# A two-layer decoder on one chip: two experts in F32R, context keys projected earlier, key masks on ScalarE, and a new order in the opening and the rotary attention

## The chip, the cores and the metric

The kernel runs on all 8 cores of one Trainium2 chip. Each core takes 4 of the 32 batches and computes them alone; nothing passes between cores. The metric is device time in microseconds (us) of the slowest core. PE is TensorE, DVE is VectorE, ACT is ScalarE, POOL is GpSimd, SP is SyncE, which issues most DMAs.

## The reference, cut to what matters

```python
# x, ctx: (32, 64, 128); 16 heads of 8; all float32
x = _layernorm(x + _L0_attn_ref(x, ...))            # A: linear attention, phi = elu + 1, not causal
x = _layernorm(x + _L0_xattn_ref(x, ctx, ctx, ...)) # B: causal softmax attention over ctx
x = _layernorm(x + _L0_ffn_ref(x, ...))             # C: 2 shared and 4 routed experts, top 2 of 4
x = _layernorm(x + _L1_attn_ref(x, ...))            # D: causal self attention, rotated q and k
x = _layernorm(x + _L1_xattn_ref(ctx, x, mask, ..)) # E: attention over ctx, relative bias, key mask
x = _layernorm(x + _L1_ffn_ref(x, ...))             # F: last of 8 experts, times its gate probability
return x
# A                                                 # C
kv = jnp.einsum('bshd,bshm->bhmd', pk, v)           rh = jax.nn.relu(einsum('bsd,edf->bsef', x, rw1) + rb1)
z = 1.0 / (jnp.einsum('bshd,bhd->bsh', pq,          eo = einsum('bsef,efo->bseo', rh, rw2) + rb2
           pk.sum(axis=1)) + 1e-06)                 # the two largest of softmax(x @ gate_w) weigh eo
```

## The kernel before

A core has 256 tokens, in two tiles (t = 0, 1) of 128, two batches each. The program is written by hand for each engine: each engine runs its own list in order, and semaphores alone tie the lists together. There is no scheduler; what stands earlier in an engine's list goes first, even if it waits.

**Opening and layer A (L285 to L366).** SP issues the loads in order: the turned input `xT_0`, one row of ones and biases (`row`, L287; it waits until POOL has zeroed all 900 columns, L1359), two parts of `pack_a`, the turned context, and so on; ACT issues the key and value weights (L743). PE first runs seven matmuls on zeros (`keep_busy`, L318, fill), then adds the bias rows of keys (L327) and values (L329), then the keys (L334), the values (L337) and the queries (L341). ACT takes exponential and relu of keys and queries. DVE copies the values (`v_ones`, L964), then forms `phi_k` (L969). PE makes the state (L350), DVE masks it (L983), PE applies it (`lin_out`, L358). Three fill matmuls stand between.

**Context.** `project_context` (L366, L369) projects keys, then values, of layer B's context, then of E's, behind `lin_out`. ACT copies B's keys (`kT_B`, L765). Layer B needs them once per head of each half, masked to that head's rows: 8 copies `k_heads_B`, of which ACT makes 3 (L769) and DVE 5 (L1045).

**A normalization** is `collect` (L1023), `variance` (L1027, and L1031 for POOL), `deviation` and `normalize` (L1038). The deviation is a power on POOL (L1303) for pairs of layer and tile in `BY_POWER`, or a logarithm and an exponential on ACT (L792, L794) for those in `BY_LOG`. Tiles 0 and 1 of layer A are both in `BY_POWER`.

**Attention (B, D, E).** `turn_x` (L375) turns a tile, ACT copies it (`take_xT`, L798), PE projects, adds causal masks as two bf16 matmuls of 512 columns (`masks`, L380) and the scores (L441). DVE takes row maxima (L1083) and shifts (L1097), ACT exponentials (L827), PE turns the probabilities (L455), ACT and DVE copy them, PE multiplies with the values (L482). In PE's list the scores of layer B's tile 0 stand behind the turning of tile 1.

**Layer C.** A hidden step is a matmul of a 128-column block of an expert's first weights with the tokens: `hidden_half` (L593) for one tile, `hidden` (L602) for both tiles at once, 256 columns. `hidden` does blocks 8 to 19, that is the routed experts 2, 3 and 4 of the list of six, and in the same step two output matmuls (L618) for each tile's earlier block. ACT applies relu (L867). All of it is float32. DVE runs the gate in steps, adds the bias sum (`b_sum`, L1201) and sums outputs (L1206, L1211). POOL adds the key mask to E's bias table meanwhile (`rel_keys`, L1354).

**Layer D.** For each tile t and kind i (0: keys, 1: queries) `open_rotated` (L423) puts the bias into a bank, `project_rotated` (L400) adds the projection and its turned copy, DVE multiplies by cosine and sine (`rope_products`, L1064, L1071) and adds (`rope_sum`, L1078). ACT masks keys for 4 heads (`mask_keys`, L819), POOL for 4 (L1345); PE projects values (L408), ACT copies them (L759).

The lines that set the order in the opening and in D, on PE and DVE:

```python
            keep_busy(ps_s[1][1], 3)
            for t in range(T):
                lin_out(t)
            project_context(0, "B")
...
            mask_keys_B(KEYS_B_DVE[0:1])
            normalize(0, 0, y_A[:, 0, :])
            mask_keys_B(KEYS_B_DVE[1:2])
            normalize(0, 1, y_A[:, 1, :])
            mask_keys_B(KEYS_B_DVE[2:])
...
                    maximum(lay, t)
                    if lay is LAYER_D and t == 0:
                        rope_sum(1, 1)
```

Of the kernel before, what the change touches and what calls it, by code (L numbers as in the profile page):

```python
# [9 lines left out]
ALU = mybir.AluOpType  # L10
# [24 lines left out]
BY_LOG = ((1, 0), (2, 0), (3, 0), (3, 1), (5, 1))  # L35
BY_POWER = ((0, 0), (0, 1), (1, 1), (2, 1), (4, 0), (4, 1), (5, 0))
# [3 lines left out]
START_FILL = 7  # L40
# [6 lines left out]
KEYS_ACT = 4  # L47
KEYS_B_ACT, KEYS_B_DVE = range(0, 3), range(3, 8)


def _columns(widths):
# [23 lines left out]
    ("D_bq", D), ("D_bk", D), ("D_bq_turned", D), ("D_bk_turned", D)])  # L75

# [28 lines left out]
def build(nc, x, xT_in, ctxT_in, pack_a, pack_b, pack_c, rows, w_experts, b2_rows, rel_table, key_mask, out):  # L105
    with ExitStack() as ctx:
# [70 lines left out]
        base_e = sb("base_e", [P, T, NR])  # L177
        minus_mean, gate_centred, turned_y = sb("minus_mean", [P, P]), sb("gate_centred", [P, NR]), sb("turned_y", [P, P])
# [11 lines left out]
        def names(*which):  # L190
            return [sem(f"s_{n}") for n in which]

        s_pa_first, s_pa_q, s_pa, s_pb, s_pc, s_rows, s_pb_first, s_x_in, s_xT_in, s_ctx_in, s_mask_in, s_out = names(
            "pa_first", "pa_q", "pa", "pb", "pc", "rows", "pb_first", "x_in", "xT_in", "ctx_in", "mask_in", "out")
        s_w_in = [sem(f"s_w_in{e}") for e in range(EXPERTS)]
        s_b2_in = sem("s_b2_in")
        s_nothing, s_row_zero, s_zeros, s_minus_half, s_const, s_base_e = names(
            "nothing", "row_zero", "zeros", "minus_half", "const", "base_e")
# [5 lines left out]
        s_context_mm, s_kT, s_vB, s_vE = names("context_mm", "kT", "vB", "vE")  # L204
# [17 lines left out]
        s_sum_F = sem("s_sum_F")  # L222
        s_minus_mean, s_centred_mm, s_centred, s_turned_sum_mm, s_turned_sum = names(
# [44 lines left out]
        SHARED_SUM = NE + 2  # L268
        SUMS = SHARED_SUM + NE

# [13 lines left out]
        def _(sp):  # L284
            sp.dma_start(xT_0[:], xT_in).then_inc(s_xT_in, 16)  # L285
            sp.wait_ge(s_row_zero, 1)
            sp.dma_start(row[0:1, :], rows).then_inc(s_rows, 16)  # L287
            sp.dma_start(pa[:, FIRST_A:SECOND_A], pack_a[:, FIRST_A:SECOND_A]).then_inc(s_pa_q, 16)
            sp.dma_start(pa[:, SECOND_A:], pack_a[:, SECOND_A:]).then_inc(s_pa, 16)
            sp.dma_start(ctxT[:], ctxT_in).then_inc(s_ctx_in, 16)  # L290
# [23 lines left out]
        def _(pe):  # L314
# [6 lines left out]
            def lin_project():  # L321
# [3 lines left out]
                pe.wait_ge(s_rows, 16)  # L325
                for t in range(T):
                    pe.matmul(ps_t[t][:, 0:D], ones, R("bkv_lin")[:, 0:D], start=True, stop=False)  # L327
                for t in range(T):
                    pe.matmul(ps_s[1][0][:, t * D:(t + 1) * D], ones, R("bkv_lin")[:, D:], start=t == 0, stop=False,  # L329
                              skip_group_check=True)  # L330
# [5 lines left out]
                for t in range(T):  # L336
                    mm = pe.matmul(ps_s[1][0][:, t * D:(t + 1) * D], xT_0[:, tok(t)], A("wkv_lin")[:, D:], start=False,  # L337
                                   stop=True, skip_group_check=True)
# [23 lines left out]
            def project_context(i, n):  # L362
# [3 lines left out]
                pe.matmul(ps_s[1][i][:, N:2 * N], W(f"{n}_wk"), ctxT[:], start=True, stop=True)  # L366
# [325 lines left out]
            keep_busy(ps_s[1][1], 3)  # L692
            for t in range(T):
                lin_out(t)
            project_context(0, "B")
            project_context(1, "E")
# [45 lines left out]
        def _(act):  # L742
# [20 lines left out]
            def take_context():  # L763
                act.wait_ge(s_context_mm, 1)
                act.activation(kT["B"][:], ps_s[1][0][:, N:2 * N], ACT.Identity, bias=W("B_bk")).then_inc(s_kT, 1)  # L765
                act.wait_ge(s_pa, 16)
                act.wait_ge(s_kT, 1)
                for i in KEYS_B_ACT:
# [725 lines left out]
```

## Time and profile before

| what | us |
|---|---|
| median of 2 runs | 89.1 (88.99 to 89.2) |
| the profiled execution | 90.09 |
| span of its slowest core, number 7 | 88.2 |
| spans of the other cores | 85.8 to 88.0 |
| mean granted TensorE clock of core 7, share of full | 1.000 |

The profile is one execution on its slowest core. A span runs from the core's first to its last instruction; the profiled execution's own time is 1.9 us longer. Busy PE time is not PE at its peak, since matmuls are pipelined and their ends are modelled. A float32 matmul shows as two records.

### The profile page before, as it was taken

The page shows a single profiled execution, that of the slowest core. Times are in us where ns is not written, and L with a number is a line of the kernel's source. Part 1 is how long each engine was busy: PE and PEld are TensorE (multiplying, and loading weights), DVE is VectorE, ACT ScalarE, POOL GpSimd, SP SyncE. Part 2 cuts the span into 40 slices and gives each one's busy share as a digit, 9 for nine tenths or more (in the row PEclk, how much of TensorE's full clock was granted, in tenths as well). Part 3 has the DMA queues.
Part 4 walks back from the last instruction along what each step waited for, and adds up shares of the span by engine and source line. Part 5 has one row for each costly group of instructions (what it writes and reads, how often), then busy time and mean ns, then how long its engine had stood idle before and what let it go on. Part 6 is the DMA issues. An engine that isn't in the chain of part 4 may idle for free.

```text
span 88.2 us, 1896 instructions; the slowest of 8 cores (85.8 to 88.2 us)
## 1 busy us (share of the span) xinstructions
PE 77.2 (88%) x697; PEld 59.0 (67%) x697; DVE 53.0 (60%) x163; ACT 50.0 (57%) x132; POOL 24.2 (27%) x33
## 2 busy tenths in 40 slices
PE   6998996979967999999999898979998899989910
PEld 2595463327856999999999797417884347979900
DVE  0204899798833107089123477599864998756770
ACT  4115066559346466855554716768948279837670
POOL 7410247100002694000000024789000000118920
PEclk9999999999999999999999999999999999999999
DMA  1799899999993000000000000000000000000002
GB/s 36 136 207 253 272 273 309 323 299 296 243 214 99 11 0 0 4 0 0 0 7 0 0 0 0 0 0 7 0 0 0 0 0 7 0 0 0 0 0 60
DMA packets 3193, 6.74 MB, mean 76 GB/s; under 512 B 369, under 2 KB 1777, under 8 KB 3186
## 3 DMA queue, kind: packets, MB, share of 16 engines
q1 hardware_dynamic: 2898, 6.44, 27.1%
q10 hardware_dynamic: 288, 0.20, 0.7%
q8 instruction: 5, 0.08, 0.5%
q14 instruction: 2, 0.02, 0.1%
HBM read 6.50 MB, written 0.13 MB: 75 GB/s over the span
## 4 chain that ended last, share of the span: by engine, by line
PE 61%; DVE 22%; ACT 6%; issue 4%; POOL 3%; ACTq 0%; POOLq 0%; DVEq 0%
PE ps_s L441 7%; PE ps_s L618 7%; PE ps_s L593 6%; PE ps_s L602 6%; DVE row_max L1083 6%; PE ps_s L318 4%; PE ps_m L618 4%; PE ps_m L482 4%; DVE shifted L1097 2%; PE ps_t L455 2%; ACT probs L827 2%; PE ps_m L493 2%; PE ps_t L618 2%; POOL g_exp L1320 2%; DVE x_new L1038 2%
## 5 line engine op out<-in xcount | busy, mean ns | idle before, releaser
L867 ACT ACTIVATE shifted<-ps_s,pc 128x128 f32<-128x128 f32 (+1 forms) x44 | 16.6, 395 | 10.5 <-PE ps_s L593 5.9
L1303 POOL TENSOR_TENSOR rstd<-var_eps,minus_half 128x1 f32<-128x1 f32 x7 | 4.1, 584 | 50.4 <-DVE var_eps L1031 50.3
L593 PE MATMUL ps_s<-xT,w_ff 128*128 128x128 f32 x64 | 11.6, 281 | 0.7 <-issue 0.7
L593 PEld LDWEIGHTS ps_s<-xT,w_ff 128*128 128x128 f32 x64 | 9.1, 192 | 1.1 <-issue 0.9
L618 PE MATMUL ps_s<-w_ff,shifted 128*128 128x128 f32 x48 | 8.7, 282 | 0.0
L1083 DVE TENSOR_REDUCE row_max<-ps_s 128x16 f32<-128x1024 f32 x6 | 7.3, 1223 | 1.9 <-PE ps_s L441 1.7
L1097 DVE TENSOR_TENSOR shifted<-ps_s,row_max 128x512 f32<-128x512 f32 x12 | 7.7, 685 | 0.2
L618 PEld LDWEIGHTS ps_s<-w_ff,shifted 128*128 128x128 f32 x48 | 7.2, 191 | 0.3
L602 PE MATMUL ps_s<-xT,w_ff 128*128 128x256 f32 x24 | 7.2, 380 | 0.0
L827 ACT ACTIVATE probs<-shifted 128x512 f32<-128x512 f32 x9 | 5.5, 631 | 2.6 <-DVE shifted L1097 2.5
L455 PEld LDWEIGHTS ps_t<-pa,probs 128*128 128x128 f32 x36 | 3.8, 140 | 4.3 <-ACT probs L827 4.0
L455 PE MATMUL ps_t<-pa,probs 128*128 128x128 f32 x36 | 5.7, 286 | 1.0 <-ACT probs L827 0.6
L441 PE MATMUL ps_s<-k_heads_B,qT 64*64 64x512 f32 x32 | 4.8, 610 | 0.8 <-DVE k_heads_B L1045 0.5
L618 PE MATMUL ps_t<-w_ff,shifted 128*128 128x128 f32 x32 | 5.2, 289 | 0.3 <-ACT shifted L867 0.3
L618 PEld LDWEIGHTS ps_m<-w_ff,shifted 128*128 128x128 f32 x32 | 4.8, 191 | 0.4
L1354 POOL TENSOR_TENSOR rel_keys<-rel,key_neg 128x1024 f32<-128x1024 f32 x2 | 4.7, 2352 | 1.0 <-DMA rel<-in_rel_table 1.0
L618 PE MATMUL ps_m<-w_ff,shifted 128*128 128x128 f32 x32 | 4.9, 274 | 0.0
L318 PE MATMUL ps_s<-nothing 128*128 128x512 bf16 x10 | 4.0, 556 | 0.9 <-POOL nothing L1358 0.9
L618 PEld LDWEIGHTS ps_t<-w_ff,shifted 128*128 128x128 f32 x32 | 4.3, 190 | 0.7 <-ACT shifted L867 0.6
L846 ACT COPY probsT<-ps_t 128x512 f32<-128x512 f32 x6 | 3.5, 586 | 0.5 <-PE ps_t L455 0.2
L1336 POOL TENSOR_TENSOR k_heads_B<-kT_E,pa 128x2048 f32<-128x2048 f32 x1 | 3.6, 3632 | 0.4 <-DVE qkT L1078 0.4
L1038 DVE TENSOR_SCALAR x_new<-ps_m,mean_var,rstd 128x128 f32<-128x128 f32 x6 | 2.4, 408 | 2.1 <-ACT rstd L794 1.3
(199 smaller groups left out, 160.9 us busy)
## 6 DMA issues: line engine op xcount, KB each, us to landing
w_ff<-in_w_experts SPq DMA_DIRECT2D x7, 512.0 KB, 12.6
pc<-in_pack_c SPq DMA_DIRECT2D x1, 606.0 KB, 10.1
rel<-in_rel_table SPq DMA_DIRECT2D x2, 256.0 KB, 16.3
b<-in_b_rows SPq DMA_DIRECT2D x1, 448.0 KB, 17.0
pb<-in_pack_b SPq DMA_DIRECT2D x1, 289.5 KB, 4.7
pa<-in_pack_a SPq DMA_DIRECT2D x1, 140.0 KB, 2.9
pb<-in_pack_b SPq DMA_DIRECT2D x1, 128.5 KB, 3.7
xT<-in_xT SPq DMA_DIRECT2D x1, 128.0 KB, 2.5
```

The costliest lines, as they stand in the source:

```text
L318: pe.matmul(bank_[:], nothing[:].broadcast_to([P, P]), nothing[:].broadcast_to([P, 512]), start=True, stop=True)
L441: mm = pe.matmul(ps_s[t][half][batch(b), :], q[rows_, batch(b)], k_heads[lay.name][rows_, t * BT + b, :, :], start=False, stop=True, skip_ ...
L455: mm = pe.transpose(ps_t[half][:, i * P:(i + 1) * P], probs[:, t, first:first + 2, :], ident)
L593: pe.matmul(h_bank[(mine - 1) % 3][:, tok(t)], w1(expert(f, j), j % FB), xT[:, 1 + 3 * f, tok(t)], start=True, stop=True).then_inc(s_mm1, 1)
L602: pe.matmul(h_bank[(step(0, j) - 1) % 3][:, 0:N], w1(e, j % FB), xT[:, 1, :], start=True, stop=True)\
L618: pe.matmul(acc_bank[group][t][:, t * D:(t + 1) * D], h[:, (f * C_BLOCKS + j) % RING, tok(t)], w2(e, j % FB), start=first and f == 0 and ( ...
L827: act.activation(probs[:, t, some, :], shifted[:, t, some, :], ACT.Exp, scale=HD**-0.5 if lay is not LAYER_E else 1.0).then_inc(s_exp, 1)
L867: act.activation(h[:, k % RING, some], bank_[:, some], ACT.Relu if f == 0 else ACT.Gelu, bias=W("C_b1" if f == 0 else "F_b1")[:, j:j + 1]) ...
L1038: dve.tensor_scalar(x_new[:, n, t, :], y, mean_var[:, t, 0:1], rstd[:, t, :], ALU.subtract, ALU.mult)\
L1083: dve.tensor_reduce(row_max[:, t, :], ps_s_tile[t][:].rearrange("p (h k) -> p h k", k=S), AX.X, ALU.max)\
L1097: dve.tensor_tensor(shifted[:, t, some, :], ps_s[t][half][:].rearrange("p (h k) -> p h k", k=S), row_max[:, t, some].unsqueeze(2).broadcas ...
L1354: pool.tensor_tensor(rel_keys[:, t, :, :], rel[:], key_neg[:, t, :].unsqueeze(1).broadcast_to([P, H, S]), ALU.add)\
```

## The change

1. SP: the row's first 384 columns (ones, A's biases) are zeroed by DVE's first instruction and loaded by a transfer of their own; the rest follows after `pack_a`.
2. PE, opening: six fill matmuls for seven; the value biases go behind the values. DVE forms `phi_k` ahead of the copy of the values.
3. B's context keys are projected between the state and `lin_out`, the values behind it; two of three fill matmuls there go. ACT then makes 6 of the 8 masked copies, around the deviation of layer A's tile 0, which moves to ACT. DVE makes 2, and its list does all of tile 0's normalization that it can before tile 1's.
4. Layer C: for the list's experts 3 and 4, DVE splits first weights and tokens into a rounded part (`w_hi`, `x_hi`, type F32R) and the rest (`w_lo`, `x_lo`); `hidden` then runs three F32R matmuls for one float32 matmul. POOL's `rel_keys` wait for the last split.
5. Layer D: the masks of tile 0 and both bias openings of tile 1 stand ahead of the turning of tile 1; three of ACT's masks of tile 0 stand ahead of its copy of tile 1; DVE makes both products of tile 1, then the sum of the queries, then of the keys, all ahead of the row maximum.

```diff
-BY_LOG = ((1, 0), (2, 0), (3, 0), (3, 1), (5, 1))
-BY_POWER = ((0, 0), (0, 1), (1, 1), (2, 1), (4, 0), (4, 1), (5, 0))
+BY_LOG = ((0, 0), (1, 0), (2, 0), (3, 0), (3, 1), (5, 1))
+BY_POWER = ((0, 1), (1, 1), (2, 1), (4, 0), (4, 1), (5, 0))
...
-START_FILL = 7
+START_FILL = 6
...
-KEYS_ACT = 4
-KEYS_B_ACT, KEYS_B_DVE = range(0, 3), range(3, 8)
+KEYS_ACT, MASK_SPLIT = 4, 3
+KEYS_B_ACT, KEYS_B_DVE = range(0, 6), range(6, 8)
...
+        SPLIT = (NS + 1, NS + 2)
...
-            sp.wait_ge(s_row_zero, 1)
-            sp.dma_start(row[0:1, :], rows).then_inc(s_rows, 16)
+            sp.wait_ge(s_row_first_zero, 1)
+            sp.dma_start(row[0:1, 0:FIRST_ROW], rows[:, 0:FIRST_ROW]).then_inc(s_rows_first, 16)
...
+                if n == "B":
+                    pe.wait_ge(s_v_lin, 1)
+                pe.matmul(ps_s[1][i][:, N:2 * N], W(f"{n}_wk"), ctxT[:], start=True, stop=True)\
+                    .then_inc(s_context_keys, 1)
+
+            def project_context_values(i, n):
+
+                if n == "B":
+                    pe.wait_ge(s_kT, 1)
...
+                if e in SPLIT:
+                    n, block_ = SPLIT.index(e), slice(j % FB * P, (j % FB + 1) * P)
+                    to = h_bank[(step(0, j) - 1) % 3][:, 0:N]
+                    pe.wait_ge(s_w_lo, n + 1)
+                    pe.wait_ge(s_x_lo, T)
+                    pe.matmul(to, w_hi[:, n, block_], x_hi[:], start=True, stop=False)
+                    pe.matmul(to, w_lo[:, n, block_], x_hi[:], start=False, stop=False)
+                    pe.matmul(to, w_hi[:, n, block_], x_lo[:], start=False, stop=True).then_inc(s_mm1, 1)
+                    return
...
+            masks(LAYER_D, 0)
             open_rotated(1, 0)
+            open_rotated(1, 1)
             turn_x(2, 1)
-            open_rotated(1, 1)
             project_rotated(1, 0)
             project_rotated(1, 1)
-            masks(LAYER_D, 0)
...
+            mask_keys_B(KEYS_B_ACT[0:3])
+            deviation(0, 0)
+            mask_keys_B(KEYS_B_ACT[3:5])
             take_xT(0, 0)
+            mask_keys_B(KEYS_B_ACT[5:])
             take_q(LAYER_B, 0)
...
             take_xT(2, 0)
+            mask_keys(0, range(0, MASK_SPLIT))
             take_xT(2, 1)
-            for t in range(T):
-                mask_keys(t)
+            mask_keys(0, range(MASK_SPLIT, KEYS_ACT))
+            mask_keys(1, range(0, KEYS_ACT))
...
+            def split_weight(e):
+                n = SPLIT.index(e)
+                dve.wait_ge(s_w_in[e], 16)
+                dve.tensor_copy(w_hi[:, n, :], w_ff[:, e, 0:F]).then_inc(s_w_hi, 1)
+                dve.wait_ge(s_w_hi, n + 1)
+                dve.tensor_tensor(w_lo[:, n, :], w_ff[:, e, 0:F], w_hi[:, n, :].bitcast(F32), ALU.subtract)\
+                    .then_inc(s_w_lo, 1)
...
             attention_body(LAYER_B)
+            for e in SPLIT:
+                split_weight(e)
+            for t in range(T):
+                split_input(t)
...
             rope_products(1, 0)
+            rope_products(1, 1)
+            rope_sum(1, 1)
             rope_sum(1, 0)
-            rope_products(1, 1)
...
+                pool.wait_ge(s_x_lo, T)
                 pool.wait_ge(s_key_neg, 1)
```

`split_input` does for `x_hi` and `x_lo` of one tile, once its turned copy is there, what `split_weight` does for the weights.

DVE in the opening of before, from the residual of layer A's tile 0 (`y_A`) to the copy of layer B's values:

```order
L1009 TENSOR_TENSOR y_A<-heads,x_in 128x128
L1003 TENSOR_TENSOR heads<-ps_m,den_inv 128x128
L1023 BN_STATS stats<-y_A 128x6
L1009 TENSOR_TENSOR y_A<-heads,x_in 128x128
L1027 BN_AGGR mean_var<-stats 128x2
L1031 TENSOR_SCALAR var_eps<-mean_var 128x1
L1023 BN_STATS stats<-y_A 128x6
L1027 BN_AGGR mean_var<-stats 128x2
L1031 TENSOR_SCALAR var_eps<-mean_var 128x1
L1045 TENSOR_SCALAR k_heads_B<-kT_B,pa 128x4x64
L1038 TENSOR_SCALAR x_new<-y_A,mean_var,rstd 128x128
```

The same place in the changed kernel:

```order
L1044 TENSOR_TENSOR y_A<-heads,x_in 128x128
L1058 BN_STATS stats<-y_A 128x6
L1062 BN_AGGR mean_var<-stats 128x2
L1038 TENSOR_TENSOR heads<-ps_m,den_inv 128x128
L1044 TENSOR_TENSOR y_A<-heads,x_in 128x128
L1073 TENSOR_SCALAR x_new<-y_A,mean_var,rstd 128x128
L1058 BN_STATS stats<-y_A 128x6
L1062 BN_AGGR mean_var<-stats 128x2
L1066 TENSOR_SCALAR var_eps<-mean_var 128x1
L1080 TENSOR_SCALAR k_heads_B<-kT_B,pa 128x4x64 x2
L1073 TENSOR_SCALAR x_new<-y_A,mean_var,rstd 128x128
L1090 COPY v_heads_B<-ps_s 64x32x8 x2
```

Tile 0's mean comes ahead of tile 1's division, its normalization ahead of tile 1's statistics, and only two key masks are left.

PE in layer D of before, from the turning of tile 0 (first L375) to the scores of tile 0 (L423 opens a bank with a bias, L400 projects):

```order
L375 MATMUL ps_t<-pa,x_new 128x128
L423 MATMUL ps_s<-row 128x128 x2
L400 MATMUL ps_m<-xT,pc 128x128 x2
L400 MATMUL ps_s<-xT,pc 128x128 x2
L423 MATMUL ps_m<-row 128x128 x2
L375 MATMUL ps_t<-pa,x_new 128x128
L423 MATMUL ps_s<-row 128x128 x2
L400 MATMUL ps_m<-xT,pc 128x128 x2
L400 MATMUL ps_s<-xT,pc 128x128 x2
L380 MATMUL ps_s<-causal,id 128x512 x2
L441 MATMUL ps_s<-k_heads_D,qkT 64x512 x4
```

The same place in the changed kernel:

```order
L391 MATMUL ps_t<-pa,x_new 128x128
L439 MATMUL ps_s<-row 128x128 x2
L416 MATMUL ps_m<-xT,pc 128x128 x2
L416 MATMUL ps_s<-xT,pc 128x128 x2
L396 MATMUL ps_s<-causal,id 128x512 x2
L439 MATMUL ps_m<-row 128x128 x2
L439 MATMUL ps_s<-row 128x128 x2
L391 MATMUL ps_t<-pa,x_new 128x128
L416 MATMUL ps_m<-xT,pc 128x128 x2
L416 MATMUL ps_s<-xT,pc 128x128 x2
L457 MATMUL ps_s<-k_heads_D,qkT 64x512 x4
```

The masks and the second opening moved from behind the turning of tile 1 to ahead of it.

## Rows read from the trace of the kernel before

**Rows 1.** The page's head.
```profile
span 88.2 us, 1896 instructions; the slowest of 8 cores (85.8 to 88.2 us)
```

**Rows 2.** Chain of waits, opening: start us, length us, what.
```profile
0.88 3.17 PE ps_s L318 x7
4.05 0.85 PE ps_t L327 x4
...
6.61 0.56 PE ps_s L337 x4
7.19 0.42 DVE v_ones L964
7.62 0.21 DVE phi_k L969
...
12.83 0.75 POOL rstd L1303
13.61 0.43 DVE x_new L1038
14.04 0.99 DVE k_heads_B L1045 x3
...
15.17 1.22 PE ps_s L441 x8
```

**Rows 3.** Timeline, opening: start us, us, engine, line, op, [idle before <-releaser].
```profile
11.39 0.28 DVE L1023 BATCH_NORM_STATS2 stats<-y_A 128x6 f32<-128x128 f32 x1
...
11.79 0.17 DVE L1027 BATCH_NORM_AGGREGATE mean_var<-stats 128x2 f32<-128x6 f32 x1
...
12.25 1.30 ACT L769 ACTIVATE k_heads_B<-kT_B,pa 128x256 f32<-128x256 f32 x3
...
12.93 0.34 DVE L1038 TENSOR_SCALAR x_new<-y_A,mean_var,rstd 128x128 f32<-128x128 f32 x1
```

**Rows 4.** Timeline, layer B's normalization of tile 0.
```profile
23.98 0.18 DVE L1027 BATCH_NORM_AGGREGATE mean_var<-stats 128x2 f32<-128x6 f32 x1
...
24.82 0.41 DVE L1038 TENSOR_SCALAR x_new<-ps_m,mean_var,rstd 128x128 f32<-128x128 f32 x1 [0.66 <-ACT rstd L794]
```

**Rows 5.** Chain of waits, one step of layer C's middle loop.
```profile
41.63 0.43 PE ps_s L602 x2
42.07 0.45 PE ps_m L618 x4
```

**Rows 6.** Timeline, VectorE and POOL beside layer C.
```profile
29.40 4.66 POOL L1354 TENSOR_TENSOR rel_keys<-rel,key_neg 128x1024 f32<-128x1024 f32 x2 [0.96 <-DMA rel<-in_rel_table]
...
32.98 0.17 DVE L1150 TENSOR_REDUCE g_max<-ps_m 128x2 f32<-128x8 f32 x1 [4.09 <-PE ps_m L558]
...
33.26 0.95 DVE L1201 TENSOR_TENSOR b_sum<-b 128x128 f32<-128x128 f32 x1
...
37.28 0.49 DVE L1211 SCALAR_TENSOR_TENSOR y_C<-ps_s,y_C 128x128 f32<-128x128 f32 x2 [2.54 <-PE ps_s L618]
```

**Rows 7.** Groups by line and shape, VectorE: busy us, mean ns.
```profile
L1097 DVE TENSOR_TENSOR shifted<-ps_s,row_max 128x512 f32<-128x512 f32 x12 | 7.7, 685 | 0.2
```

**Rows 8.** Chain of waits, layer D.
```profile
55.25 0.43 PE ps_s L380 x2
...
58.02 0.21 DVE qkT L1078
```

**Rows 9.** Timeline, layer D.
```profile
53.40 0.33 PE L375 MATMUL ps_t<-pa,x_new 128*128 128x128 f32 x1 [0.40 <-DVE x_new L1038]
...
55.30 0.29 DVE L1078 TENSOR_TENSOR qkT<-rotating 128x128 f32<-128x128 f32 x1
...
55.62 1.28 ACT L819 ACTIVATE k_heads_D<-qkT,pa 128x128 f32<-128x128 f32 x4 [0.41 <-DVE qkT L1078]
...
57.13 1.13 ACT L759 COPY v_heads_D<-ps_t 64x128 f32<-64x128 f32 x4 [0.23 <-PE ps_t L408]
...
58.91 1.17 ACT L827 ACTIVATE probs<-shifted 128x512 f32<-128x512 f32 x2 [0.66 <-DVE shifted L1097]
```

More of the change, by code:

```diff
@@ L75 @@
     ("D_bq", D), ("D_bk", D), ("D_bq_turned", D), ("D_bk_turned", D)])
+FIRST_ROW = ROWS["bkv_lin"].stop
 TURNED = (("k", "k_turned"), ("q", "q_turned"))
@@ L177, in build @@
         base_e = sb("base_e", [P, T, NR])
+        w_hi, w_lo = (sb(n, [P, 2, F], F32R) for n in ("w_hi", "w_lo"))
+        x_hi, x_lo = (sb(n, [P, N], F32R) for n in ("x_hi", "x_lo"))
         minus_mean, gate_centred, turned_y = sb("minus_mean", [P, P]), sb("gate_centred", [P, NR]), sb("turned_y", [P, P])
@@ L324, in lin_project @@
                 keep_busy(ps_s[1][1], START_FILL)
-                pe.wait_ge(s_rows, 16)
+                pe.wait_ge(s_rows_first, 16)
                 for t in range(T):
                     pe.matmul(ps_t[t][:, 0:D], ones, R("bkv_lin")[:, 0:D], start=True, stop=False)
-                for t in range(T):
-                    pe.matmul(ps_s[1][0][:, t * D:(t + 1) * D], ones, R("bkv_lin")[:, D:], start=t == 0, stop=False,
-                              skip_group_check=True)
                 pe.wait_ge(s_pa_first, 16)
@@ L336, in lin_project @@
                 for t in range(T):
-                    mm = pe.matmul(ps_s[1][0][:, t * D:(t + 1) * D], xT_0[:, tok(t)], A("wkv_lin")[:, D:], start=False,
+                    pe.matmul(ps_s[1][0][:, t * D:(t + 1) * D], xT_0[:, tok(t)], A("wkv_lin")[:, D:], start=t == 0,
+                              stop=False, skip_group_check=True)
+                for t in range(T):
+                    mm = pe.matmul(ps_s[1][0][:, t * D:(t + 1) * D], ones, R("bkv_lin")[:, D:], start=False,
                                    stop=True, skip_group_check=True)
@@ L360, in lin_out, with project_context_keys @@
                 mm.then_inc(s_lin_out, 1)
-            def project_context(i, n):
+            def project_context_keys(i, n):
                 pe.wait_ge(s_ctx_in, 16)
                 pe.wait_ge(s_pb_first if n == "B" else s_pb, 16)
-                pe.matmul(ps_s[1][i][:, N:2 * N], W(f"{n}_wk"), ctxT[:], start=True, stop=True)
+                if n == "B":
[5 more added lines that the diff above has]
+                    pe.wait_ge(s_kT, 1)
                 for b in range(BC):
@@ L813, in take_q, with mask_keys @@
                     act.copy(qT[:, t, :], ps_m[t][:, 0:P]).then_inc(s_q, 1)
-            def mask_keys(t):
+            def mask_keys(t, some):
                 act.wait_ge(s_rope_k, t + 1)
-                for i in range(KEYS_ACT):
+                for i in some:
                     last = act.activation(k_heads["D"][:, t * BT:(t + 1) * BT, i, :],
@@ L962, in lin_features @@
             def lin_features():
+                for t in range(T):
+                    dve.wait_ge(s_lin_exp, t + 1)
+                    dve.scalar_tensor_tensor(phi_k[:, t, :], exp_k[:, t, :], 1.0, relu_k[:, t, :], ALU.min, ALU.add)\
+                        .then_inc(s_phi_k, 1)
                 dve.wait_ge(s_lin_kv, T + 1)
@@ L966, in lin_features @@
                     .then_inc(s_v_lin, 1)
-                for t in range(T):
-                    dve.wait_ge(s_lin_exp, t + 1)
-                    dve.scalar_tensor_tensor(phi_k[:, t, :], exp_k[:, t, :], 1.0, relu_k[:, t, :], ALU.min, ALU.add)\
-                        .then_inc(s_phi_k, 1)
             def lin_queries():
@@ L1253, in feed_forward_F @@
                     normalize(5, t, y_F[:, t, :])
+            dve.memset(row[:, 0:FIRST_ROW], 0.0).then_inc(s_row_first_zero, 1)
             dve.memset(eps[:], EPS).then_inc(s_eps, 1)
@@ L1310, in make_constants @@
                 pool.tensor_copy(causal[:], W("causal")).then_inc(s_const, 1)
-                for t in range(T):
-                    deviation(0, t)
+                deviation(0, 1)
                 pool.wait_ge(s_mask_in, 16 * BT)
```

55 lines of the change are left out of this document (33 added, 22 removed).

## The prediction

> **What bounds the kernel now.** I first read the page's head: the slowest core spans 88.2 us [rows 1]. The profiled execution took 90.09 us, 1.9 us of it outside the span, and the median of the runs shown is 89.1. My sum is made on the profiled execution, whose slowest core had a poorer stretch than the median run; the difference it gives is then taken off 89.1.
>
> Second I read the chain of waits in order of time. It says that no engine bounds the kernel as a whole: layer follows layer, and in each a short chain of TensorE, VectorE and ScalarE work sets the end. Three stretches matter here. In the opening (0 to 15 us) the chain runs through the fill matmuls, the projections, VectorE's copy of the values, then `phi_k`, and later through two POOL powers, the normalization of tile 1 and three key masks on VectorE [rows 2]. In layer C's middle loop TensorE alone is on it, 0.43 us of hidden matmul and 0.45 us of four output records in each step [rows 5]. In layer D it runs through the causal masks, the scores of tile 0, a row maximum, one rotary sum and the scores of tile 1 [rows 8]. Third I read the timeline of each stretch for the idle time before the instructions that the change touches [rows 3, 6, 9].
>
> **Term 1, the opening.** One of seven fill matmuls goes: 3.17 / 7 = 0.45 us [rows 2]. The projections behind it are slow at first: four records take 0.85 us, but only 0.56 us at L337, where the rate rose midway. If that rise keeps its place in time, a third of the gain is lost: I take 0.3 (ends 0.1 and 0.45). In the order of before, `phi_k` stands behind the copy of the values, and its 0.21 us [rows 2] is on the chain. It moves ahead, into VectorE's wait for the values. So the state matmuls start 0.5 us sooner. The row's first part is no later than the whole row was, because TensorE went from the fill straight into L327 [rows 2].
>
> Then tile 0's normalization. Between its statistics (11.39, for 0.28 us) and its mean (11.79) [rows 3] no work of tile 1 stands any more, about 0.1 us, and its deviation goes to ScalarE. From mean to `x_new` took 1.14 us by POOL (11.79 to 12.93 [rows 3]) and 0.84 us by ScalarE in layer B (23.98 to 24.82 [rows 4]). So `x_new` of tile 0 starts 0.5 + 0.1 + 0.3 = 0.9 us sooner, at about 12.0. ScalarE is free for that: three key masks take 1.30 us [rows 3], and with the keys projected right behind the state matmuls they end near 10.7, before the mean near 11.1. The fourth and fifth lie in the wait for the transposed tile, the sixth in the wait for the query projection.
>
> But the scores of tile 0 stand behind the transpose of tile 1 in TensorE's queue. Its statistics now follow `x_new` of tile 0, at about 12.2. Statistics to `x_new` took 1.54 us for tile 0 (11.39 to 12.93 [rows 3]); the same again gives 13.7, no sooner than the 13.61 of before [rows 2]. It ends near 14.1, and a transpose and its wait bring the scores to about 14.3 instead of 15.17 [rows 2]. What is gone are the 0.99 us of three masks behind it [rows 2]; VectorE's two remaining masks lie within its wait for POOL. Value: minus 0.85 us, with ends minus 0.3 and minus 1.05. From there layer B keeps its spacing. I let ScalarE's copy of the second context (moved with everything else) cost nothing: it lies beside these scores.
>
> **Term 2, the two experts.** Eight of the twelve 256-column hidden matmuls become three F32R matmuls each. The F32 one is two records of 0.216 us, 0.43 together [rows 5]. The trace has no F32R matmul. From below, bf16 streams 512 columns in 0.215 us [rows 8], so 256 in 0.108. From above stands a whole F32 matmul, 0.43. Between them stands one F32 record, 0.216. I take the low end with the spacing that records of that length show when each has its own weight load, 0.45 / 4 = 0.111 us [rows 5]: 3 x 0.111 = 0.333, a gain of 0.10 a step and 0.80 us for eight. I choose the low end because three full matmuls would replace one otherwise.
> The Trainium skill, "FP8 and Floating Point Precision", section TensorE Precision Notes, has true FP32 as four passes through the array, and reduced FP32 as data truncated as it is read; by it one pass each gives an estimate of three quarters of the F32 time, 0.325 us a step. The trace agrees on the four: 0.43 is four times 0.108.
>
> The price is paid on VectorE: a cast and a subtraction of 512 columns per expert, and the same of 128 columns per tile. 512 columns of two operands take 0.69 us [rows 7], and I take that for the cast too; with about 0.3 us for each of the four short ones that is 4 x 0.69 + 4 x 0.3 = 4.0 us. They stand behind the last normalization of layer B and ahead of the gate, where VectorE sat idle 4.1 us [rows 6]. So: nothing. Without that cover each microsecond beyond it would move the gate's two steps, then ScalarE's exponential and the activations queued behind that.
>
> POOL's `rel_keys` (4.66 us from 29.40 [rows 6]) now wait for the last split and run from about 31.5 to 36.2, before-times less the shift. `b_sum` already took 0.95 us beside POOL [rows 6], and could now wait twice that. VectorE has 2.5 us idle before it adds the first outputs [rows 6]: nothing lost.
> The Trainium skill, "SBUF — State Buffer", on the shared port pair of VectorE and GpSimd, has it as an exclusive lock held for a whole instruction, the loser blocked. The rows agree: `b_sum` ended at 34.21, just after POOL's 34.06. By the lock the catch-up ends about 1 us later, inside idle time, so the sum stays.
>
> **Term 3, layer D.** The masks (0.43 us [rows 8]) and the opening of tile 1's second bank (four records, 0.45 at the spacing of [rows 5]) go ahead of tile 1's transpose, before which TensorE sat idle 0.4 us [rows 9]: it comes up to 0.48 us later. Of what stood behind it, the masks are saved whole, and of the opening what did not lie in the wait for the transposed copy; scores of tile 0 start 0.1 to 0.2 us sooner. The rotary sum of the keys of tile 1 now comes last: from 55.30 [rows 9] to about 56.2. ScalarE's four masks of 1.28 us and value copies of 1.13 us [rows 9] follow it, which end near 58.8, and the first exponential, at 58.91 in before [rows 9], gains only 0.1. Tile 1's scores, which waited for the query sum behind the row maximum (58.02 [rows 8]), start when ScalarE's masks end, near 57.85 instead of 58.25; ScalarE's transposed copies of tile 0 then stop tile 1's exponential at a gain of 0.2 to 0.3. Value: minus 0.25 us, with ends plus 0.3 and minus 0.45.
>
> **Sum.** 0.85 + 0.80 + 0.25 = 1.9 us: the span goes to 86.3, the profiled time to 88.2, the median from 89.1 to 87.2. The layers E and F and their last POOL powers are untouched.
>
> **Rivals.**
> (a) F32R is slow: slower than before. Place: layer C's loop, where nothing hides TensorE. The whole change breaks even when a 256-column F32R matmul takes (0.433 + 1.1 / 8) / 3 = 0.19 us. At one F32 record's 0.216 the step is 0.65 and the loop loses 1.7 us: 89.1 - 1.1 + 1.7 = 89.7. At 0.433 it loses 6.9: 94.9. For it: no row shows F32R; against: 0.43 is four times bf16's rate, so F32's length comes from repeated passes. 0.08, half of it at the upper price.
> (b) Tile 1 holds the opening. POOL's power for tile 1 now meets VectorE's two masks, 0.7 us of work; in before it took 0.75 us [rows 2] beside a normalization and one mask. If it waits for both, `x_new` comes 0.5 later and the opening keeps 0.35: 87.7. For it: that neighbourhood; against it: the power got through then. 0.2.
> By the lock of the Trainium skill's "SBUF — State Buffer" (shared port pair) POOL would be blocked for one mask or two; that is this rival.
> (c) Layer D loses. ScalarE's chain of masks and copies starts 0.9 us later, and slips past the maximum: 0.3 us lost instead of 0.25 gained, 87.75. For it: only 0.1 us stands between. 0.12.
>
> **How the numbers follow.** The forecast has 0.6, its own range 86.6 to 87.8. The limit of 2%, about what a measurement of this kernel can tell from no change, lies at 87.3, almost on it: faster gets a little over half of the forecast's share, plus the tail where terms 1 and 3 reach their better ends (86.6) and little from the rivals, 0.48. Slower by over 2% needs (a) at its upper price or a mishap: 0.06. The rest is 0.46. The range reaches from the better ends, 86.2, over (b), (c) and both together, 88.3, a little way towards (a): 88.8.
>
> **What would show it.** Right: first scores of layer B near 14.3 on a core like this one; three records of about 0.11 us spacing in eight steps of 0.78 us; VectorE's splits ended before the gate; tile 1's scores of layer D no longer released by a rotary sum. Wrong: a TensorE wait for `x_new` of tile 1 beyond 14.5, F32R records 0.2 us apart, or layer D's first exponential right behind ScalarE's value copies with its row maximum long done.

## The result and the profile after

The changed kernel takes 87.77 us (median of 11 runs, 87.51 to 88.4) against 89.25 of the kernel before in the same timing; the ratio is 0.984 with a 95% interval of 0.9812 to 0.9868. Timed again later it was 87.69 against 89.46, ratio 0.9808 (0.9765 to 0.9851). The forecast was 87.2 in a range of 86.2 to 88.8. Ratios and mean spans here and below leave out executions in a slower state, over 1.5% above the fastest of their kernel (1 of 13 of the changed kernel in its first timing, 3 of 6 of `e9`).

The profiled execution of the changed kernel took 87.62 us. The head of its page answers to [rows 1]:

```profile
span 85.8 us, 1925 instructions; the slowest of 8 cores (84.5 to 85.8 us)
```

The chain of waits (each step is what released the next) in the opening on that slowest core, core 2, answers to [rows 2] (start us, length us, what):

```profile
0.88 2.74 PE ps_s L326 x6
3.62 1.15 PE ps_t L335 x4
...
7.17 0.44 DVE v_ones L1003
7.65 0.52 PE ps_s L358 x4
...
13.21 0.61 POOL rstd L1355
13.85 0.44 DVE x_new L1073
14.33 0.33 PE ps_m L391
14.66 1.09 PE ps_s L457 x8
```

`phi_k` and the masks on VectorE are off the chain. What holds the scores now is tile 1: POOL's power, its normalization, its transposition. That the copy of the values starts no sooner than on core 7 of before (7.17 against 7.19) has its reason in these rows, TensorE's timeline on core 2 (with the weight load that waits for the row) and, below, on core 0:

```profile
3.55 0.93 PEld L335 LDWEIGHTS ps_t<-row 128*128 128x128 f32 x4 [0.83 <-DMA row<-in_rows]
...
3.55 1.23 PE L335 MATMUL ps_t<-row 128*128 128x128 f32 x4
4.57 1.06 PE L339 MATMUL ps_t<-pa,xT 128*128 128x128 f32 x4
```
```profile
3.53 0.77 PE L335 MATMUL ps_t<-row 128*128 128x128 f32 x4
4.14 0.61 PE L339 MATMUL ps_t<-pa,xT 128*128 128x128 f32 x4
```

Both cores start the projections together, but on core 2 the same four records take 1.06 us, not 0.61: one starts every 0.21 us instead of every 0.11. That is about half the rate, as at the lower of TensorE's two levels (1.2 GHz), though the granted clock reads 1.00 on both cores, and on core 2 it goes on so to about 6.8 us. The eight cores of this one execution copy the values anywhere from 5.57 to 7.17.

Layer C's loop, chain of waits, answers to [rows 5]; a step is 0.80 us instead of 0.88:

```profile
36.87 0.44 PE ps_m L643 x4
37.31 0.12 PE ps_s L623
37.44 0.12 PE ps_s L624
37.67 0.44 PE ps_m L643 x4
```

(The chain leaves out the third record; three fill the 0.36 us between the outputs.) VectorE and POOL beside it, timeline, answer to [rows 6]:

```profile
28.18 0.41 DVE L1235 CAST w_hi<-w_ff 128x512 fp32r<-128x512 f32 x1
28.62 0.69 DVE L1237 TENSOR_TENSOR w_lo<-w_ff,w_hi 128x512 fp32r<-128x512 f32 x1
...
31.01 0.29 DVE L1244 TENSOR_TENSOR x_lo<-xT,x_hi 128x128 fp32r<-128x128 f32 x1
31.38 0.17 DVE L1183 TENSOR_REDUCE g_max<-ps_m 128x2 f32<-128x8 f32 x1
...
31.66 2.29 DVE L1249 TENSOR_TENSOR b_sum<-b 128x128 f32<-128x128 f32 x1
33.98 2.54 DVE L1254 SCALAR_TENSOR_TENSOR y_C<-b_sum,x_new 128x128 f32<-128x128 f32 x2
```
```profile
31.44 4.72 POOL L1406 TENSOR_TENSOR rel_keys<-rel,key_neg 128x1024 f32<-128x1024 f32 x2 [3.63 <-issue]
```

The splits fill 28.18 to 31.30, 3.1 us, and end before the gate's maximum. `b_sum` and the next addition stand still for most of POOL's two instructions and end with them.

Layer D, timeline, answers to [rows 8, 9]:

```profile
53.77 0.49 DVE L1113 TENSOR_TENSOR qkT<-rotating 128x128 f32<-128x128 f32 x2
...
54.30 1.28 ACT L849 ACTIVATE k_heads_D<-qkT,pa 128x128 f32<-128x128 f32 x4 [1.93 <-DVE qkT L1113]
...
54.39 1.22 DVE L1118 TENSOR_REDUCE row_max<-ps_s 128x16 f32<-128x1024 f32 x1
...
55.49 1.11 ACT L786 COPY v_heads_D<-ps_t 64x128 f32<-64x128 f32 x4
...
55.65 1.29 DVE L1132 TENSOR_TENSOR shifted<-ps_s,row_max 128x512 f32<-128x512 f32 x2
...
56.63 1.15 ACT L858 ACTIVATE probs<-shifted 128x512 f32<-128x512 f32 x2
```

The first exponential starts right behind ScalarE's value copies (end 56.60), with the row maximum a microsecond old: ScalarE's chain now holds it.

From here on the stages are compared by starts of instructions that every kernel has, on each of the eight cores of a profile. V is VectorE's copy of the values, M layer B's first row maximum, G the gate's maximum, Y the last addition of layer C (to `y_C`), X layer D's first exponential, E layer E's first row maximum, end that of the last normalization. The numbers are medians of the eight cores; within a kernel most cores lie within 0.02 us of them, except for V itself (lowest to highest is given). The single cores that stand further off come up again below.

| kernel | V | V to M | M to G | G to Y | Y to X | Y to E | E to end |
|---|---|---|---|---|---|---|---|
| before | 5.83 to 7.19 | 9.22 | 15.61 | 18.00 | 7.93 | 17.94 | 17.26 |
| changed | 5.57 to 7.17 | 8.61 | 15.60 | 17.38 | 7.87 | 17.84 | 17.26 |
| e1_all_f32 | 5.73 to 6.83 | 8.61 | 15.61 | 18.00 | 7.88 | 17.84 | 17.26 |
| e2_fill7 | 5.77 to 7.22 | 8.62 | 15.61 | 17.38 | 7.88 | 17.84 | 17.26 |
| e3_old_D | 5.61 to 6.96 | 8.62 | 15.61 | 17.38 | 7.93 | 17.95 | 17.26 |
| e4_scores_first | 5.72 to 7.11 | 8.27 | 15.62 | 17.38 | 7.88 | 17.84 | 17.26 |
| e6_scores_keys_first | 5.64 to 6.74 | 8.27 | 15.61 | 17.38 | 8.10 | 18.07 | 17.26 |
| e7_one_pass | 5.58 to 7.10 | 8.61 | 15.61 | 15.48 | 7.88 | 17.84 | 17.26 |
| e9_scores_values_three | 5.61 to 6.82 | 8.27 | 16.53 | 16.16 | 7.68 | 17.66 | 17.27 |
| e10_old_opening | 6.00 to 7.29 | 9.22 | 15.61 | 17.38 | 7.88 | 17.83 | 17.63 |
| e11_power | 5.71 to 7.02 | 8.80 | 15.60 | 17.38 | 7.88 | 17.84 | 17.26 |
| e12_features_after | 5.90 to 6.86 | 8.88 | 15.61 | 17.37 | 7.88 | 17.84 | 17.26 |

The change takes 0.61 us off V to M, 0.62 off G to Y and 0.10 off Y to E: 1.33 us on nearly every core. The mean core's span (the mean over cores and executions) is 85.20 and 85.26 us in the two timings of the changed kernel, and 86.57 to 86.85 in three timings of the kernel before. Where both were timed together it fell by 1.31, from 86.57 to 85.26, no more than the stages give, so no gain in V shows there. The rest of the fall in the time lies elsewhere: the slowest core stands 0.62 us above the mean instead of 0.82, and the time outside the slowest core's span is 1.81 us instead of 2.02. What shortened that part isn't known; it is 2.03 in `e1` and 2.02 in `e10` too.

### The profile page after: what moved, and what is told of

It is laid out like the page before. It is cut to its first block, busy times and chain, and to the rows that moved or that the text cites. A ratio compares the mean times of both kernels' runs of the same rounds, so it can differ in the third digit from the quotient of the medians.

```text
span 85.8 us, 1925 instructions; the slowest of 8 cores (84.5 to 85.8 us)
## 1 busy us (share of the span) xinstructions
PE 75.3 (88%) x700; PEld 58.5 (68%) x702; DVE 59.0 (69%) x168; ACT 51.7 (60%) x137; POOL 23.0 (27%) x32
## 4 chain that ended last, share of the span: by engine, by line
PE 58%; DVE 20%; ACT 11%; issue 4%; POOL 3%; ACTq 0%; POOLq 0%
PE ps_s L643 7%; PE ps_m L498 5%; PE ps_s L609 5%; PE ps_m L643 4%; PE ps_s L457 4%; PE ps_s L326 3%; DVE row_max L1118 3%; ACT k_heads_D L849 3%; DVE stats L1058 2%; PE ps_t L471 2%; ACT probs L858 2%; PE ps_m L509 2%; PE ps_s L627 2%; PE ps_t L643 2%; POOL g_exp L1371 2%
## 5 line engine op out<-in xcount | busy, mean ns | idle before, releaser
L1355 POOL TENSOR_TENSOR rstd<-var_eps,minus_half 128x1 f32<-128x1 f32 x6 | 3.4, 566 | 45.9 <-DVE var_eps L1066 45.9
L849 ACT ACTIVATE k_heads_D<-qkT,pa 128x128 f32<-128x128 f32 x8 | 2.7, 392 | 3.7 <-DVE qkT L1113 3.7
L643 PEld LDWEIGHTS ps_m<-w_ff,shifted 128*128 128x128 f32 x32 | 4.3, 190 | 0.1
L326 PE MATMUL ps_s<-nothing 128*128 128x512 bf16 x7 | 3.1, 594 | 0.9 <-POOL nothing L1410 0.9
L1058 DVE BATCH_NORM_STATS2 stats<-ps_m 128x6 f32<-128x128 f32 x6 | 1.8, 298 | 3.0 <-PE ps_m L509 2.8
```

What stands on the lines that cost most here:

```text
L326: pe.matmul(bank_[:], nothing[:].broadcast_to([P, P]), nothing[:].broadcast_to([P, 512]), start=True, stop=True)
L643: pe.matmul(acc_bank[group][t][:, t * D:(t + 1) * D], h[:, (f * C_BLOCKS + j) % RING, tok(t)], w2(e, j % FB), start=first and f == 0 and ( ...
L849: last = act.activation(k_heads["D"][:, t * BT:(t + 1) * BT, i, :], qkT[:, t, 1, :].rearrange("p (b s) -> p b s", b=BT), ACT.Copy, scale=A ...
```

## The experiments

**The F32R experts undone.** `e1_all_f32`:

```diff
-        SPLIT = (NS + 1, NS + 2)
+        SPLIT = ()
...
-            for t in range(T):
-                split_input(t)
...
-                pool.wait_ge(s_x_lo, T)
```

> The changed kernel with its two split experts in F32 again; the casts and subtractions on VectorE are left out with them. Theory A, the eight F32R steps save 0.08 us each (0.88 to 0.80 in the two traces) and all of it is on the path: from the gate's maximum to the last addition of layer C 18.0 us instead of 17.37 on every core, the time 87.77 + 0.64 = 88.4, ratio to the kernel before 0.991. Theory B, the splits and the late relative keys cost something that hides a part of the saving (the sum of VectorE's blocked b_sum and late first output): the stage grows by less than 0.5 us, the time 88.1 or less.

88.41 us, ratio 0.9844 (0.9798 to 0.989). The time alone decides nothing, as the kernel before was at 89.83 in this timing. G to Y does: 18.00, theory A. The splits are free too: M to G is 15.60 with them and 15.61 without.

**Seven fill matmuls again.** `e2_fill7` sets `START_FILL = 7`.

> The changed kernel with seven fill matmuls as before instead of six. Theory A, the shorter fill is worth little: TensorE waits for the row's landing at 3.4 to 3.67 anyway, and on the core that ends last its rate rises near 7 us whatever the fill; the copy of the values on the slowest core starts 0 to 0.2 us later than 7.17, the time rises by at most 0.2, ratio 0.984 to 0.987. Theory B, the fill is on the path with the 0.3 us that the prediction took (or all of its 0.45): ratio 0.988 to 0.989.

87.86 us, ratio 0.9768 (0.972 to 0.9815). The latest core copies the values at 7.22 and the earliest at 5.77; in the changed kernel it was 7.17 and 5.57. The mean core's span is 85.31 against 85.20 and 85.26, and from one execution of a kernel to the next it varies by up to half a microsecond (85.0 to 85.6 here). Theory A: the shorter fill is worth about 0.1 us on the mean core at most, and nothing that shows on the latest.

**Layer D's old order.** `e3_old_D` (PE, ScalarE and VectorE as before):

```diff
-            masks(LAYER_D, 0)
             open_rotated(1, 0)
+            turn_x(2, 1)
             open_rotated(1, 1)
-            turn_x(2, 1)
...
+            masks(LAYER_D, 0)
...
+                    if lay is LAYER_D and t == 0:
+                        rope_sum(1, 1)
...
             rope_products(1, 0)
+            rope_sum(1, 0)
             rope_products(1, 1)
-            rope_sum(1, 1)
-            rope_sum(1, 0)
```

> The changed kernel with layer D's order of before on TensorE, ScalarE and VectorE. Theory A, the order is worth what the two traces show on every core: from the last addition of layer C to the maximum of layer E's first tile 17.83 us with the change and 17.95 without, so 0.12 us longer here, ratio 0.985. Theory B, the prediction's 0.25: ratio 0.987, and 18.08 us in that stretch. Theory C, the difference of the traces comes from elsewhere (POOL's later relative keys, no old work of POOL at that time): no change of the stretch.

88.33 us, ratio 0.9834 (0.9791 to 0.9877). Y to E 17.95: theory A, the order is worth 0.11 us. The time rose by more, 0.6 us, but not in the cores: the mean core's span is 85.17, and 2.54 us lie outside the slowest core's span instead of 1.81. Why is open.

**Scores ahead of tile 1's transposition.** `e4_scores_first`:

```diff
-            turn_x(0, 1)
-
             scores(LAYER_B, 0, 0)
             scores(LAYER_B, 0, 1)
+            turn_x(0, 1)
...
+            take_context_E()
             take_xT(0, 1)
-            take_context_E()
```

> The changed kernel with layer B's scores of tile 0 ahead of the transposition of tile 1 on TensorE, and ScalarE's copies of the second context ahead of its copy of that transposition. Theory A, the scores of tile 0 waited only for the normalization of tile 1, which stands ahead of them in the queue: the queries of tile 0 are there at 14.16, so the scores start 0.37 us sooner (7.05 us behind the copy of the values instead of 7.42), and since tile 0 leads the chain through layer B, 0.3 us of it is left in the time: 87.45, ratio 0.980. Theory B, tile 1 then holds layer B: its scores end after VectorE's shifts of tile 0, its row maximum starts as late as in the changed kernel, and the gain in the time is under 0.1 us, ratio 0.983 or more.

87.29 us, ratio 0.9716 (0.9663 to 0.9769), with e1 to e3 in one timing. V to M falls to 8.27, and M to G stays: theory A. On its core 4, in the timeline, the scores now follow the queries, while tile 1 is still being normalized:

```profile
13.79 0.43 DVE L1072 TENSOR_SCALAR x_new<-y_A,mean_var,rstd 128x128 f32<-128x128 f32 x1 [0.19 <-POOL rstd L1354]
...
14.15 1.19 PE L457 MATMUL ps_s<-k_heads_B,qT 64*64 64x512 f32 x8 [0.46 <-ACT qT L840]
```

**The changed kernel once more**, beside e6 to e8.

> The changed kernel as it is, timed beside the three others. Theory A, the change is worth 1.33 us on every core in its fixed parts (0.61 opening behind the copy of the values, 0.62 layer C, 0.10 layer D) and on the mean core 0.3 us more in the opening up to that copy: the mean of all cores' spans is 85.2 as in the first timing, and the ratio lies in the first interval, 0.981 to 0.987. Theory B, the lower ratios of the first four experiments (their kernel before took 89.83 against 89.25) come from the kernel before being slower in that place, by the single cores that lose about 1 us: then the ratio is again near 0.977 where the kernel before is near 89.8.

87.69 us, mean core 85.26; the ratio, 0.9808, falls just outside the first interval. That the kernel before varies with the timing (89.25, 89.46 and 89.83 here) is seen; a choice between A and B it doesn't give.

**Keys first in layer D**, on top of e4. `e6_scores_keys_first`:

```diff
             rope_products(1, 0)
+            rope_sum(1, 0)
             rope_products(1, 1)
             rope_sum(1, 1)
-            rope_sum(1, 0)
```

> The kernel with layer B's scores of tile 0 first, and in layer D the keys' rotary sum of tile 1 first: VectorE does products, sum of the keys, products, sum of the queries. Theory A, ScalarE's chain of key masks and value copies bounds layer D's first exponential since the change (its value copies end at 56.60, the exponential starts at 56.63 while its input was ready at 56.28): with the keys' sum 0.7 us sooner, the stretch from the last addition of layer C to that exponential falls from 7.88 by the 0.35 us to 7.55, and the stretch to layer E's first maximum from 17.84 by 0.1 to 0.35. Theory B, VectorE's shifts and the second row maximum hold tile 1 whatever ScalarE does: the first stretch falls and the second stays at 17.84.

87.78 us, ratio 0.9812 (0.9769 to 0.9854). Neither theory: Y to X and Y to E grew by 0.23. The timeline of core 4 shows why, VectorE ahead of POOL:

```profile
51.84 0.29 DVE L1112 TENSOR_TENSOR qkT<-rotating 128x128 f32<-128x128 f32 x1
...
52.50 0.91 DVE L1112 TENSOR_TENSOR qkT<-rotating 128x128 f32<-128x128 f32 x1
53.33 1.21 DVE L1117 TENSOR_REDUCE row_max<-ps_s 128x16 f32<-128x1024 f32 x1
```
```profile
52.20 1.05 POOL L1395 TENSOR_TENSOR k_heads_D<-qkT,pa 128x512 f32<-128x512 f32 x1 [1.67 <-DVE qkT L1112]
```

The keys' sum sets POOL's masks going, and the queries' sum behind it takes 0.91 us instead of 0.29: it ends 0.16 us behind POOL's mask, and the row maximum behind it is late. In the changed kernel both sums are done before POOL can start (53.77 for both, above), so the order that looked late for ScalarE protects VectorE. The Trainium skill, "SBUF — State Buffer", section SBUF: two separate sides, has the shared port pair as an exclusive lock between a GpSimd instruction that reads SBUF and VectorE's instructions with two SBUF inputs, the loser blocked to the end; the rows agree.

**One F32R matmul of three.** `e7_one_pass` leaves out the two matmuls with the low parts, so the hidden values of two experts are rounded.

> The changed kernel with only the first of the three F32R matmuls in each of the eight steps (the two with the low parts are left out, so the hidden values of two experts are rounded). Theory A, each F32R matmul of 256 columns costs 0.119 us, one third of what the step of 0.80 leaves beside four output records at 0.111: the step falls to 0.56 and the stretch from the gate's maximum to layer C's last addition from 17.38 to 15.5. Theory B, the matmul runs at 0.108 as the prediction's rows had it and 0.035 us a step is a fixed cost of going from F32 to F32R and back: the step is 0.80 - 0.216 = 0.58, the stretch 15.65. Theory C, ScalarE's activations or TensorE's waits bound the step from 0.65 on: the stretch stays above 16.1.

85.69 us, ratio 0.9575 (0.9529 to 0.9621). G to Y is 15.48: theory A, 1.90 us for 16 matmuls, 0.119 each. The Trainium skill, "FP8 and Floating Point Precision", section TensorE Precision Notes, has true FP32 as four passes; by one pass each three matmuls would be an estimate of 0.325 us, and 0.356 is measured.

**A third expert in F32R.** `e8_three_experts`:

```diff
-        SPLIT = (NS + 1, NS + 2)
+        SPLIT = (NS, NS + 1, NS + 2)
```

> The changed kernel with a third expert in F32R, the first routed one: four more steps, and a cast and a subtraction of 512 columns more on VectorE ahead of the gate (1.1 us). Theory A, the gate and the relative keys have that much room: the stretch from the row maximum of layer B to layer C's last addition falls from 32.98 by four times 0.08 to 32.66. Theory B, the splits now end 1.1 us later than the gate's logits, the gate's weights or the first output sums come late to TensorE, and the stretch stays or grows by up to 1.1 us.

87.3 us, ratio 0.9751 (0.9705 to 0.9798), against 0.9808 of the changed kernel in the same timing; mean core 84.81 against 85.26. Its profile fell in an execution that took 231.92 us and gives no stages; those of e9, with the same edit, give M to Y 32.69 (16.53 + 16.16) where the changed kernel has 32.98. Theory A: the gate comes 0.9 us later, and the shorter steps give 0.3 us more than that back.

**The three edits together.** `e9_scores_values_three` is e4, e8 and this, with ScalarE's copies of tile 0 ahead of its masks of tile 1 in the same way:

```diff
             turn_x(2, 1)
+            project_values(0)
             project_rotated(1, 0)
```

> Three edits on the changed kernel: layer B's scores of tile 0 first, the third expert in F32R, and in layer D the value projection of tile 0 in TensorE's wait for the transposed tile 1, with its copies on ScalarE ahead of the key masks of tile 1. Theory A, ScalarE alone held layer D's first exponential (value copies end 56.60, input ready 56.28), and with two of the four copies moved into its idle 1.9 us the exponential starts when its input is there: from the last addition of layer C to it 7.55 us instead of 7.87, to layer E's first maximum up to 0.3 less than 17.84; the opening behind the copy of the values 8.27; row maximum to layer C's last addition 32.66 instead of 32.98; together 0.96 us, the mean core 84.25, ratio near 0.972. Theory B, the value projections delay TensorE's projections of tile 1 and with them VectorE's maximum, and layer D stays within 0.1 us of 7.87 and 17.84; theory C, the third expert's splits make the gate late and 32.98 stays.

87.94 us over all six executions (86.46 to 88.71), no better than the changed kernel; the ratio of the three that count is 0.9753 (0.9696 to 0.9811). V to M is 8.27, M to G grew by 0.93 and G to Y fell by 1.22, Y to X is 7.68 and Y to E 17.66: 0.81 us in all, where 0.96 was expected. In layer D that is between A and B: ScalarE no longer holds the exponential, VectorE's shift does, 0.19 us earlier. I had read the input as ready at 56.28; it was nearer 56.44. On its core 4:

```profile
54.20 0.56 ACT L785 COPY v_heads_D<-ps_t 64x128 f32<-64x128 f32 x2
55.02 1.17 ACT L857 ACTIVATE probs<-shifted 128x512 f32<-128x512 f32 x2 [0.27 <-DVE shifted L1132]
```

The mean core's span over all six executions, 84.58, is 0.6 to 0.7 below the changed kernel's, but in five of the six one or two cores end far behind the rest (spans of 85.5 to 86.8 us), and the time is that of the slowest. On core 0 of the profile the windows show where (us, PE busy (records), granted clock, DMA):

```profile
16.00:18.00 2.00, 2.00 (x10) 0.50 0.98 309
18.00:20.00 2.00, 1.76 (x16) 0.84 1.03 330
20.00:21.00 1.00, 1.00 (x32) 1.00 0.88 258
```

TensorE's granted clock fell to 0.50, its lower level (1.2 GHz), in layer B; M to G is 17.81 there and 17.84 on core 3, and 16.52 or 16.53 on the other six cores. Why it falls more often here was not tried.

**The opening of before with the other two parts.** `e10_old_opening` is the kernel before with `SPLIT`, its functions and layer D's order added.

> The kernel before with only the two F32R experts and the new order of layer D; the opening is that of before. Theory A, the parts add up: from the copy of the values to layer B's row maximum 9.22 us as before, layer C 17.38, layer D 17.84, and the mean core 0.72 us below the kernel before of the same timing, ratio 0.992. Theory B, what makes single cores lose about 1 us between layer B's row maximum and the gate (16 of 160 core spans of the kernel before, 4 of 136 of the changed one, lie that far out) goes with the new opening: then the slowest core of this kernel stands as far above its mean core as that of before, 0.8 to 1.0 us, and not 0.6 to 0.75 as in the changed kernel.

89.08 us, ratio 0.9967 (0.9938 to 0.9997). V to M, G to Y and Y to E are as theory A has them. But E to end is 17.63 on all cores, 0.37 us more than in any other kernel, and the mean core, 86.24, is 0.35 below the 86.59 of before and not 0.72: the 0.37 lie in one place, a stall of VectorE ahead of its last addition in layer F, for which the trace names no releaser but VectorE's own instruction before (core 2):

```profile
82.13 0.35 DVE L1274 SCALAR_TENSOR_TENSOR y_F<-ps_t,g_probs,x_new 128x128 f32<-128x128 f32 x1 [0.42 <-DVE g_probs L1209]
```

TensorE's last output ends at 81.65 there. Theory B stays open: the slowest core is 0.78 us above the mean, but that of the kernel before is at 0.74 in this timing, and that of the changed kernel at 0.76 and 0.62 in its two, so this measure doesn't tell the kernels apart.

**Tile 0's deviation back on POOL.** `e11_power` moves (0, 0) from `BY_LOG` to `BY_POWER`.

> The changed kernel with the deviation of tile 0 back on POOL's power. Theory A, the prediction's 0.3 us (1.14 by POOL, 0.84 by ScalarE, from the mean to the normalization) is on the path, as tile 1's statistics stand behind tile 0's normalization on VectorE: from the copy of the values to layer B's row maximum 8.9 instead of 8.61. Theory B, tile 1's own chain has slack of that size and the stretch stays within 0.1 of 8.61.

88.34 us, ratio 0.9887 (0.9831 to 0.9944). V to M is 8.80: 0.19 us on the path, between the two. On its core 1, from mean to normalization is 1.04 us and not the 1.14 of [rows 3]:

```profile
11.19 0.18 DVE L1061 BATCH_NORM_AGGREGATE mean_var<-stats 128x2 f32<-128x6 f32 x1
...
12.23 0.35 DVE L1072 TENSOR_SCALAR x_new<-y_A,mean_var,rstd 128x128 f32<-128x128 f32 x1
```

**The key features behind the values.** `e12_features_after` puts the loop over `phi_k` behind the copy again.

> The changed kernel with the key features behind the copy of the values on VectorE, as before. Theory A, the 0.21 us of the second feature product stand on the path again: the stretch from the copy of the values to layer B's row maximum is 8.82 instead of 8.61. Theory B, TensorE waits for something else there (the copy lands first, the state matmuls follow the query projection) and the stretch stays within 0.1 of 8.61.

87.93 us, ratio 0.9838 (0.9809 to 0.9867). V to M is 8.88: theory A, at 0.27 us.

## Why the prediction was right in direction and too large in size

The sign and most of the mechanisms held, and the time fell in the range; the sum was too large, 1.9 us where the medians show 1.5 and the stages 1.33. Luck is in the medians: in the second timing they show 1.77, and 0.2 us of that lies outside the spans, where the sum has no term. A gain over 2% had the largest chance, 0.48 against 0.46 for a change within 2%; the first timing has a gain of 1.6%.

**Term 1, the opening: 0.85 forecast, 0.61 behind V measured, and about 0.1 ahead of it at most.** The step that failed is the fill: "I take 0.3". By e2 it is 0.1 on the mean core at most. One fill matmul less lets the projections start 0.43 us sooner; on core 7 of before they started at

```profile
3.84 1.06 PE L327 MATMUL ps_t<-row 128*128 128x128 f32 x4
```

and on five cores of the changed kernel at 3.41 or 3.42. On the other three they start at 3.53, 3.55 and 3.67, with the weight load that waits for the row. "The row's first part is no later than the whole row was" was true, but the shorter fill no longer hides its landing there. More is lost to the rate: where it rises late, the records that started sooner run slow. The prediction saw this and took off a third. But its 0.56 us at L337 stands for four records, some of them still 0.21 us apart; by the 0.45 of four at the higher rate [rows 5] against 0.85, a rise that keeps its place takes nearly half, and 0.24 would have been left. That the rise keeps its place was not tried by itself. The deviation on ScalarE is worth 0.19 (e11), not 0.3: 0.1 us of the POOL row that I took was the neighbourhood of before. The features ahead of the values are worth 0.27 (e12), not 0.21. From 0.61, 0.15 is left for the moved work of tile 1 and the masks if the parts add up; it was not tried apart. That the scores of tile 0 stand behind the transposition of tile 1 was right, and e4 prices it: 0.34 us, still there to be had. The first scores came at 14.59, not near 14.3.

**Term 2, F32R: 0.80 forecast, 0.62 measured.** Right in mechanism, mis-sized in one figure: an F32R matmul of 256 columns costs 0.119 us (e7), where I took the 0.111 of short F32 records; a step is 0.80, not 0.78. The price on VectorE was nothing, as forecast (M to G in e1), and the splits were shorter than the 4.0 us that I gave them, 3.1, as the cast of 512 columns takes 0.41. `b_sum` stood 2.29 us beside POOL, and that cost nothing either.

**Term 3, layer D: 0.25 forecast, 0.11 measured (e3).** The first exponential was put at a gain of 0.1, and got 0.06; the step that failed is the 0.2 to 0.3 of tile 1's exponential that I let stand behind it, as Y to E has 0.11 in all. The sign that I had named as wrong, the exponential right behind ScalarE's value copies, is what the profile shows. Once e9 moves two copies away, 0.18 us comes out of Y to E.

**The rivals.** F32R is not slow: (a) fell, 0.119 against its 0.19. In (b) the place was right and the mechanism wrong: tile 1 does hold the opening, but POOL's power took 0.61 us beside VectorE's two masks, against 0.55 and 0.57 for its two later ones up to layer D, so no lock kept it for a mask or two. (c) had the right chain; it took back 0.14 of the 0.25, and no more.

## What to carry to other kernels

A chain's saving counts only up to the next thing that arrives: before a fill or a wait is shortened, look up when the transfer that it covered lands, and at which rate the work that it lets start sooner will run. When two instructions feed another engine that locks VectorE out, issue the one that VectorE still needs first, then the one that sets the other engine going. In a queue that runs in order, work on the second tile ahead of the first tile's critical instruction makes the first wait for the second; here moving it was worth 0.34 us, more than any edit of the opening that was undone alone.

## What was not expected of the hardware

The eight cores of one execution leave the opening's slow rate at different times, though all have done the same work. In the windows of the changed kernel, core 2 does half as many records as core 0 in the same microsecond, and the granted clock reads 1.00 on both (us, PE busy (records), granted clock, DMA):

```profile
4.40:5.40 1.00, 1.00 (x6) 1.00 0.86 164
```
```profile
4.40:5.40 1.00, 1.00 (x12) 1.00 0.75 209
```

V then differs by 1.0 to 1.6 us between cores, as much as the whole change is worth, and the time takes the latest core.

A single core can lose about a microsecond later as well. On core 0 of e9 and core 5 of the kernel before the granted clock falls to 0.50 for about 3 us in layer B, and M to G is 1.28 and 0.99 us longer. On core 7 of the kernel before, the one that the prediction's rows come from, M to G is 16.57, 0.96 longer, with a granted clock of 1.00 throughout; 0.70 of it is one place in which TensorE stands idle and the trace names no releaser (timeline):

```profile
28.82 0.38 PE L593 MATMUL ps_s<-xT,w_ff 128*128 128x128 f32 x1 [0.70 <-issue]
```

What sets either is open. And e10's 0.42 us stall of VectorE, the same on all eight cores and in no other kernel, is open too.
